# Second attention layer: image-token probabilities by a VectorE block transpose and four DMA transfers instead of TensorE transposes

### What is the reference?

```python
scores_t = jnp.einsum('bhsd,bhtd->bhst', q, k_t) * attn_scale
probs_t = jax.nn.softmax(scores_t, axis=-1)
text_out = jnp.einsum('bhst,bhtd->bhsd', probs_t, v_t)
...
attn_scores = jnp.einsum('bhsd,bhnd->bhsn', q, k_ip) * attn_scale
qsem = jnp.einsum('bhst,bte->bhse', probs_t, text_ehs)
qsem = _l2norm(qsem)
ip_n = _l2norm(ip_ehs)
sem = jnp.einsum('bhse,bne->bhsn', qsem, ip_n)
fused = attn_scores + SEM_SCALE * sem
probs_ip = jax.nn.softmax(fused, axis=-1)
probs_ip = probs_ip * spatial_mask[None, None, :, None]
ip_out = jnp.einsum('bhsn,bhnd->bhsd', probs_ip, v_ip)
...
out = text_out + IP_SCALE * ip_out
out = out @ W_out + b_out + residual
```

### Which lines change?

In the second layer the TensorE transposes of pip, the ScalarE copy out of PSUM and the three Newton steps go. GpSimd raises the squared norms to the power -0.5, scales the dot products by it and adds the attention scores. pip now holds 16 groups of 4 columns (head, row block); VectorE's block transpose turns 32 by 32 blocks of it into pipT, and four DMA transfers of 4 partitions each put these into rows 96 to 99 of pT: two are issued by SyncE, two by ScalarE. The norms of a unit are summed by one reduction instead of four. The last piece of the ip softmax stands first in VectorE's slot at lag 7; the value product moves from lag 7 to lag 8, behind the scores of its slot, and the output projection of the previous batch is arranged for that. The four ip rows of the values are loaded as one block, not per head.

```diff
-    PV_LAG = (6, 7)
+    PV_LAG = (6, 8)
...
+        pip = sb("pip", [P, HT * N_IP + BLK - N_IP])
+        pipT = sb("pipT", [P, HT, BLK])
...
+        pip_blocks = bass.AP(pip[:].tensor, pip[:].offset, [list(pip[:].ap[0]), [N_IP, HT], [1, BLK]])
...
+        def ip_unit(*a):
+            return of(*a, lag=7, count=G, stride=2, layers=(1,))
+        def outputs_of(slot, prev, has_cur):
+            if not has_cur:
+                return range(KC) if slot == G + 1 else ()
+            if prev == 0:
+                return [slot - G] if slot >= G else []
+            return {6: [0, 1], 7: [2], 8: [3], 9: [4]}.get(slot, [])
...
-                vip = values_ip.rearrange("(b n) (g j d) -> b n g j d", n=N_IP, j=HG, d=D)
-                for j in range(HG):
-                    rows = slice(WIN + j * N_IP, WIN + (j + 1) * N_IP)
-                    sp.dma_start(val[rows, :].rearrange("p (g j d) -> p g j d", j=HG, d=D)[:, :, j, :],
-                                 vip[b, :, :, j, :]).then_inc(valip_in, 16)
+                sp.dma_start(val[WIN:WIN_IP, :], values_ip.rearrange("(b n) c -> b n c", n=N_IP)[b]).then_inc(valip_in, 16)
+        def place_ip(queue, m, par, g, layer, blocks):
+            queue.wait_ge(pipT_done, G * (m - B) + g + 1)
+            rows = pT[(par * G + g) % 2][WIN:WIN_IP].rearrange("p h (t q r) -> p (h t) q r", t=NT, r=BLK)
+            for q in blocks:
+                queue.dma_start(rows[:, :, q, :], pipT[q * BLK:q * BLK + N_IP]).then_inc(ip_in, 16)
...
-        def refine_norm(pool, m, par, g, layer):
...
+        def ip_logits(pool, m, par, g, layer):
+            q = G * (m - B) + g
+            pool.wait_ge(norm_done, 2 * q + 2)
+            if not first(m - B, g):
+                pool.wait_ge(sem_done, q)
+            nc.gpsimd.tensor_tensor(rnorm[:], norm2[:], neg_half[:], ALU.pow).then_inc(rnorm_done, 1)
+            pool.wait_ge(rnorm_done, q + 1)
+            pool.wait_ge(dot_done, q + 1)
+            nc.gpsimd.tensor_tensor(dot[:], dot[:], rnorm[:].unsqueeze(2).to_broadcast([P, HT, N_IP]), ALU.mult).then_inc(sem_done, 1)
+            pool.wait_ge(sem_done, q + 1)
+            pool.wait_ge(att_done, 10 * (m - B) + 2 * g + 2)
+            if not first(m - B, g):
+                pool.wait_ge(pipT_done, q)
+            nc.gpsimd.tensor_tensor(logit[:], att[:, g].rearrange("p h t n -> p (h t) n"), dot[:], ALU.add).then_inc(logit_done, 1)
...
+                    if ip := ip_unit(n, par, cur, prev, slot):
+                        place_ip(sp, *ip, range(0, 2))
...
+                    if u := norm_unit(*a):
+                        copy_dot(*u)
+                    if v := ip_unit(*a):
+                        m, _, g, _ = v
+                        act.wait_ge(ip_step, 5 * (G * (m - B) + g) + 2)
+                        nc.scalar.activation(logit[:], logit[:], ACT.Exp, scale=SCALE).then_inc(ip_exp, 1)
+                    if (u := pv_unit(*a)) and u[3] == 0:
                         evac_o(*u)
-                    u = t_unit(*a)
-                    if u:
-                        m, mp, i, _ = u
+                    if u := t_unit(*a):
+                        m, mp, i, layer = u
                         g, hp = divmod(i, 2)
                         act.wait_ge(t_ready, 10 * m + i + 1)
+                        if layer == 1 and hp == 0 and not (isinstance(m, int) and m == B and g < 2):
+                            act.wait_ge(pv_ready, G * m + g - 1)
...
-                    if v := of(*a, lag=5, count=2 * G, layers=(1,)):
-                        copy_dot(*v, 1)
...
+                    if v := ip_unit(*a):
+                        place_ip(act, *v, range(2, P // BLK))
+                    if (u := pv_unit(*a)) and u[3] == 1:
+                        evac_o(*u)
...
+            def copy_dot(m, mp, g, layer):
+                q = G * (m - B) + g
+                act.wait_ge(prod_done, HG * q + HG)
+                if not first(m - B, g):
+                    act.wait_ge(logit_done, q)
+                nc.scalar.activation(dot[:], prod[:, :, L_TEXT:L], ACT.Copy).then_inc(dot_done, 1)
...
+            def context_product(m, mp, i, layer, hh):
 
                 g, hp = divmod(i, 2)
                 h = 2 * hp + hh
-                r = m - B
-                c = 20 * r + 2 * i + hh + 1
...
+                q = G * (m - B) + g
+                dve.wait_ge(g_ready, HG * q + h + 1)
+                if h == 0 and not first(m - B, g):
+                    dve.wait_ge(norm_done, 2 * q)
+                    dve.wait_ge(dot_done, q)
+                nc.vector.tensor_tensor(prod[:, h * NT:(h + 1) * NT, :], g_ps[:, :, 0:L], e_v[g][:, :, h, :],
+                                        ALU.mult).then_inc(prod_done, 1)
+            def context_norm(m, mp, g, layer):
+                q = G * (m - B) + g
+                dve.wait_ge(prod_done, HG * q + HG)
+                if not first(m - B, g):
+                    dve.wait_ge(rnorm_done, q)
+                nc.vector.tensor_reduce(norm2[:], prod[:, :, 0:L_TEXT], AX.X, ALU.add).then_inc(norm_done, 1)
+                dve.wait_ge(norm_done, 2 * q + 1)
+                nc.vector.tensor_scalar(norm2[:], norm2[:], EPS * EPS, None, ALU.max).then_inc(norm_done, 1)
 
             def ip_front(m, mp, g, layer):
-                two = (mp * G + g) % 2
-                r = m - B
-                c = 5 * (G * r + g)
-                dve.wait_ge(dotn_done, G * r + g + 1)
-                dve.wait_ge(att_done, 10 * r + 2 * g + 2)
-                for t in range(NT):
-                    last = nc.vector.scalar_tensor_tensor(out=fused[:, t], in0=att[:, g, t], scalar=SCALE, in1=dot[two][:, :, t, :],
-                                                          op0=ALU.mult, op1=ALU.add)
-                last.then_inc(ip_step, 1)
-                dve.wait_ge(ip_step, c + 1)
-                nc.vector.tensor_reduce(ip_max[:], fused[:], AX.X, ALU.max).then_inc(ip_step, 1)
-                dve.wait_ge(ip_step, c + 2)
-                nc.vector.tensor_tensor(fused[:], fused[:], ip_max[:].unsqueeze(3).to_broadcast([P, NT, HG, N_IP]),
+                q = G * (m - B) + g
+                dve.wait_ge(logit_done, q + 1)
+                nc.vector.tensor_reduce(ip_max[:], logit[:], AX.X, ALU.max).then_inc(ip_step, 1)
+                dve.wait_ge(ip_step, 5 * q + 1)
+                nc.vector.tensor_tensor(logit[:], logit[:], ip_max[:].unsqueeze(2).to_broadcast([P, HT, N_IP]),
                                         ALU.subtract).then_inc(ip_step, 1)
 
             def ip_back(m, mp, g, layer):
-                r = m - B
-                c = 5 * (G * r + g)
-                k = 2 * (G * r + g)
-                dve.wait_ge(ip_exp, G * r + g + 1)
-                nc.vector.tensor_reduce(ip_den[:], fused[:], AX.X, ALU.add).then_inc(ip_step, 1)
-                dve.wait_ge(ip_step, c + 4)
+                q = G * (m - B) + g
+                dve.wait_ge(ip_exp, q + 1)
+                nc.vector.tensor_reduce(ip_den[:], logit[:], AX.X, ALU.add).then_inc(ip_step, 1)
+                dve.wait_ge(ip_step, 5 * q + 3)
                 nc.vector.reciprocal(ip_den[:], ip_den[:]).then_inc(ip_step, 1)
-                dve.wait_ge(ip_step, c + 5)
-                nc.vector.tensor_tensor(ip_den[:], ip_den[:], mask_c[:].unsqueeze(2).to_broadcast([P, NT, HG]),
...
+                dve.wait_ge(ip_step, 5 * q + 4)
+                by_head = lambda a: a.rearrange("p (h t) -> p h t", h=HG)
+                nc.vector.tensor_tensor(by_head(ip_den[:]), by_head(ip_den[:]), mask_c[:].unsqueeze(1).to_broadcast([P, HG, NT]),
+                                        ALU.mult).then_inc(ip_step, 1)
+                dve.wait_ge(ip_step, 5 * q + 5)
+                if not first(m - B, g):
+                    dve.wait_ge(pipT_done, q)
+                nc.vector.tensor_tensor(pip[:, 0:HT * N_IP].rearrange("p (a n) -> p a n", n=N_IP), logit[:],
+                                        ip_den[:].unsqueeze(2).to_broadcast([P, HT, N_IP]), ALU.mult).then_inc(pip_done, 1)
+                dve.wait_ge(pip_done, q + 1)
+                if not first(m - B, g):
+                    dve.wait_ge(ip_in, 16 * (P // BLK) * q)
+                nc.vector.transpose(pipT[:], pip_blocks).then_inc(pipT_done, 1)
...
+                        context_product(*u, 1)
                     if u := norm_unit(*a):
-                        norm_seed(*u)
+                        context_norm(*u)
+                    if u := ip_unit(*a):
+                        ip_back(*u)
                     su = s_unit(*a)
                     if su:
                         softmax_front(*su)
-                    if not ipu and (u := pv_unit(*a)):
+                    if u := pv_unit(*a):
                         split_o_lo(*u)
                     if su:
                         key_sums(*su)
+                        key_sums_inverse(*su)
                     if u := of(*a, lag=4, count=2 * G, layers=(1,)):
-                        context_norm(*u, 0)
```

(188 more changed lines are left out.)

137 lines of the change are left out of this document (9 added, 128 removed).

### What does the profiler show before the change?

One profiled execution on the slowest core, in us unless ns is written; L12 is line 12 of the kernel. 1 busy time (PEld: TensorE's weight loads), 2 busy tenths in 40 slices (PEclk: granted clock), 3 DMA queues, 4 the chain that ended last, 5 costly groups with the idle time before them and its releaser, 6 DMA issues.

```text
span 1350.8 us, 24479 instructions
## 1 busy us (share of the span) xinstructions
PE 1269.6 (94%) x7925; PEld 1049.0 (78%) x7925; DVE 909.4 (67%) x1853; ACT 589.9 (44%) x980; POOL 442.1 (33%) x912
## 2 busy tenths in 40 slices
PE   7999988999999999999999899898998989989987
PEld 7999976777777777777877777787776877778764
DVE  3435456666666666666787787777877778788773
ACT  3324415444444444444444344454444444445442
POOL 1201014323232332423343434434434344344331
PEclk9999999999999999999999999999999999999999
DMA  8568721222131322334250211212112022020121
GB/s 262 175 250 257 284 66 53 68 86 91 53 109 42 110 83 60 103 99 142 76 156 22 82 37 44 77 39 69 49 42 78 23 66 68 28 84 19 47 71 40
DMA packets 93021, 121.80 MB, mean 90 GB/s; under 512 B 33323, under 2 KB 56859, under 8 KB 92639
## 3 DMA queue, kind: packets, MB, share of 16 engines
q1 hardware_dynamic: 88127, 98.24, 23.2%
q0 software_dynamic: 4768, 22.02, 4.9%
HBM read 82.95 MB, written 37.26 MB: 89 GB/s over the span
## 4 chain that ended last, share of the span: by engine, by line
PE 41%; issue 22%; POOL 16%; DVE 5%; ACT 1%; POOLq 1%; DVEq 0%; ACTq 0%
PE a_proj_ps L1184 23%; PE a_s_ps L1098 6%; PE a_t_ps L1118 6%; POOL a_e L728 4%; PE a_o_ps L1161 4%; POOL x_hl L720 3%; POOL a_yx L743 2%; POOL a_dot L752 2%; POOL a_y L747 2%; POOL a_yx L741 2%; POOL a_yx L745 2%; PE a_g_ps L1134 1%; DVE a_fused L1003 1%; PE a_o_ps L1143 1%; DVE a_prod L975 1%
## 5 line engine op out<-in xcount | busy, mean ns | idle before, releaser
L728 POOL TENSOR_TENSOR a_e<-a_e,a_den 128x616 f32<-128x616 f32 (+1 forms) x160 | 191.4, 1197 | 611.1 <-DVE a_den L958 611.1
L1184 PE MATMUL a_proj_ps<-x_hl,wq_hl 128*128 128x512 f32 x1200 | 308.9, 399 | 3.2 <-PEq L118 3.2
L1184 PE MATMUL a_proj_ps<-a_o_hl,wo_hl 128*128 128x512 f32 x1155 | 301.3, 400 | 4.1 <-DVE a_o_hl L931 4.1
L1184 PEld LDWEIGHTS a_proj_ps<-x_hl,wq_hl 128*128 128x128 f32 x1200 | 217.6, 189 | 53.2 <-issue 15.2
L1184 PEld LDWEIGHTS a_proj_ps<-a_o_hl,wo_hl 128*128 128x128 f32 x1155 | 207.5, 189 | 54.4 <-issue 13.4
L875 ACT ACTIVATE a_pT<-a_t_ps 96x1024 f32<-96x1024 f32 x160 | 162.9, 1018 | 103.1 <-PE a_t_ps L1118 103.0
L949 DVE TENSOR_REDUCE a_den<-a_e 128x8 f32<-128x616 f32 (+1 forms) x160 | 124.5, 778 | 116.3 <-ACT a_e L893 116.3
L1134 PEld LDWEIGHTS a_g_ps<-a_gm,a_pT 96*128 96x128 f32 x1280 | 166.2, 191 | 24.7 <-DVE a_prod L975 9.6
L941 DVE TENSOR_REDUCE a_row_max<-a_s_ps 128x8 f32<-128x616 f32 (+1 forms) x160 | 124.7, 779 | 88.3 <-PE a_s_ps L1098 88.3
L1098 PE MATMUL a_s_ps<-a_key_bd,a_q_hl 128*128 128x308 f32 x960 | 176.8, 320 | 4.0 <-DVE a_q_hl L1057 3.6
L1118 PEld LDWEIGHTS a_t_ps<-a_ident,a_e 128*96 128x96 f32 x1280 | 141.9, 129 | 47.7 <-issue 36.2
(11 more groups left out here) (100 smaller groups left out, 1223.8 us busy)
## 6 DMA issues: line engine op xcount, KB each, us to landing
a_res<-xT SPq DMA_DIRECT2D x40, 256.0 KB, 3.0
x1T<-a_outs SPq DMA_DIRECT2D x40, 256.0 KB, 3.1
a_xraw<-x1T SPq DMA_DIRECT2D x40, 256.0 KB, 2.7
a_xraw<-xT SPq DMA_DIRECT2D x35, 256.0 KB, 2.8
a_res<-x1T SPq DMA_DIRECT2D x35, 256.0 KB, 2.8
outT<-a_outs SPq DMA_DIRECT2D x35, 256.0 KB, 3.0
keys<-kst SPq DMA_DIRECT2D x20, 308.0 KB, 7.8
a_key_bd<-keys SPq DMA_DIRECT2D x320, 19.2 KB, 2.1
```

Source lines behind the costliest of these rows:

```text
L728: nc.gpsimd.tensor_tensor(v, v, r.unsqueeze(3).to_broadcast([P, 2, HG, keys_of(layer)]), ALU.mult).then_inc(prob_done, 1)
L1184: mm = nc.tensor.matmul(bank, w[:, a, k, c * P:(c + 1) * P], rhs[:, b, k, :], start=(k == 0 and a == b == 0), stop=(k == k_of - 1 and a == 1))
```

### What were the times without the change?

| | |
|---|---|
| median of 3 runs | 1354.68 us (1354.13 to 1356.21) |
| the profiled execution: its own time | 1352.72 us |
| its span in the profile | 1350.8 us |
| TensorE busy | 1269.6 us (94% of the span) |
| VectorE busy | 909.4 us (67%) |
| ScalarE busy | 589.9 us (44%) |
| GpSimd busy | 442.1 us (33%) |
| DMA | 121.80 MB, mean 90 GB/s |

### Faster or slower?

The edit cost 2.2% of the run time.

| | before | after |
|---|---|---|
| median | 1355.28 us (4 runs, 1354.13 to 1356.21) | 1384.77 us (4 runs, 1381.60 to 1390.09) |
| ratio, 95% interval | | 1.0222, 1.0189 to 1.0255 |
| span of the profiled execution | 1350.8 us | 1382.3 us |

A forecast was written before the change was run, and what follows sets the result against it. TensorE was taken to set the second layer's pace. Of at most 45.6 + 16 = 62 us won, 8 us for remaining waits and 3 us for the drain came off: 51 us, so about 1303 us, between 1288 and 1328.

The forecast's parts named there:

- The transposes and their wait leave TensorE: Second layer, TensorE: 45.6 us waiting for VectorE's softmax plus 40 x 0.40 = 16 us of transposes go, 62 us at most.
- The value product moves a whole slot later: End of the new ip chain: a DMA of about 2.1 us, covered by moving the value product a whole slot later.
- 8 us for value products that still wait: Taken off the gain: 8 us for value products still waiting, above all where SyncE reaches its transfer late behind other loads.
- The way to a slower end: ScalarE and SyncE issue late in order; 3.1 us replace 1.54 in 40 units, about 1417 us; chance of slower 0.08.
- VectorE stays under TensorE's load: VectorE drops four logit operations of 478 ns per unit and gains a transpose, so stays under TensorE's load.
- GpSimd's power operation takes about 2.7 us: One per unit where the Newton chain stood: estimated 2.7 us for 16 columns, from 5.5 us for 32.
- The drain is 3 us longer: End of the kernel: the last half drains one slot later, 3 us taken off the gain.

### Why was the prediction wrong?

The prediction was 1303 us; the kernel took 1384.77 us, beside 1355.28 us before.

**Main cause: SyncE issues its two ip transfers in order, behind a load of x that waits for GpSimd.** In slots 5 and 7 of the halves that load a next batch, the ip probabilities were transposed and ready (at 852.73 us in one of them), but SyncE stood at the x load until GpSimd had split the block whose buffer it overwrites (858.59), and issued the transfers at 859.29. TensorE's value product of the next slot waited 3.17 us for them. Of 40 value products 13 stopped so, for 34.6 us in all, and TensorE's granted clock fell with it (to 0.53 of full speed from 862 to 869 us, as that stop ended at 862.56). With SyncE's transfers moved to the front of its slot, and nothing else, no value product waited for a transfer and the kernel took 1327.8 us instead of 1384.8: the 57 us turn 2.2% slower into 1.8% faster than before. With them moved ahead of the x load, but still behind the loads of keys and values, it took 1330.6 us.

The Trainium skill, "DMA: Bandwidth & Descriptors", section "Issuing engines are not separate DMA queues", says that transfers of all issuing engines run on the same DMA engines, and that a second issuing engine saves only the time of issue, usually small beside the transfer. Here the issue was not small: SyncE's two took 1.44 us before that stop ended, and TensorE went on 1.8 us after them. What moved the time was when the issuing engine reached the instruction. On which DMA engines the transfers ran was not tested in these runs.

Point by point:

- *The transposes and their wait leave TensorE, at most 45.6 + 16 = 62 us.* They did leave it, and the bound was a little low. Where nothing stops it, TensorE is faster by more than that: with both orders mended (SyncE's transfers first, VectorE's Gram multiplication ahead of the key sums) the kernel took 1281.8 us beside 1351.0 us before, 69 us less. TensorE's busy time fell there by 30.6 us (1269.6 to 1239.0), where the sum had 16 us, taken from the start of one transpose to the next piece; the transposes' own busy time before was 26.1 us. The lower clock makes little of it (14 us of the second layer before, 10 us with both orders mended), and the rest is not traced.
- *The value product moves a whole slot later, which is more than the 2.1 us of a small DMA.* This is the step that failed. It set the landing against the slot and left out when the issue comes: 6.6 us after the data was ready in the stop above, with the landing still to follow. The slot did cover issue and landing where SyncE was free: in the last full half, which loads no x, SyncE issued 0.03 us after the transpose and TensorE did not stop.
- *8 us for value products that still wait, above all where SyncE is late behind other loads.* The right place and a wrong size, for the same reason: 34.6 us of waiting, and the clock beside it. TensorE was at the lower clock for 82 us of the second layer, against 14 before; half of the difference, about 34 us, is an estimate of its cost, for this wait and the one for the Gram multiplication (below) together. The prediction had no term for the clock.
- *The way to a slower end: every value product waits about 3.1 us, 1417 us.* Late transfers are what happened, from SyncE alone, with stops of 2.7 us on the mean (34.6 / 13), though in 13 products and not in 40. The chance of 0.08 for a slower kernel was too small: the order of SyncE's slot stood in the code, with the x load and its wait for GpSimd ahead of the transfers.
- *VectorE stays under TensorE's load.* Its load did fall, from 909 to 849 us, but the order counted. The ip chain now stands first in its slot, the Gram multiplication comes at its end, and TensorE waited 27.9 us for that. That was a second fault of the prediction, hidden behind the first: with the multiplication alone moved ahead of the key sums the kernel took 1376.5 us, only 8 us less, hardly clear of the noise, while the wait for the transfers grew to 62.1 us. With SyncE's order mended the same move took the kernel from 1327.8 to 1281.8 us.
- *GpSimd's power operation takes about 2.7 us.* It took 2.91 us, 40 times, and TensorE's waits name it nowhere.
- *The drain is 3 us longer.* From the end of the last full half to the end of the span it was 1350.8 - 1299.3 = 51.5 us before and 1382.3 - 1328.3 = 54.0 us after. Right.

For the clock, the rows say what TensorE did as it fell: it stopped for 3.17 us, and then nine projection matmuls took 4.21 us instead of 2.35. The Trainium skill, "TensorE: Matmul & The Clock Gate", section "HAM oscillation — how this bites in real kernels", describes a loop in which each wait for a transfer cools the array, so that the next piece of work starts at the lower clock. The same section of the Trainium skill charges half of the time spent there. This trace agrees on the cost: 85.3 us at the lower clock over the whole span, 41.7 us with SyncE's order mended, and the time fell by the lost wait and about half of that difference (34.6 + 21.8 = 56.4 of 57 us). Waits for a transfer are not all of it: with SyncE's order mended and no such wait left, the lower clock still held for 35 us of the second layer, and for 10 us once the Gram multiplication was moved ahead as well. Between the change and that last kernel lie 103 us: 34.6 us of waiting for the transfers, 27.7 us of waiting for the multiplication and half of 71.6 us less at the lower clock make 98 of them.

### What carries over to other kernels?

When work goes from a compute engine to a DMA, look up the queue that issues it: what stands before it in that queue's order, and what each of those instructions waits for. The landing time was the smaller part here (1.8 us after the end of the issue, against 6.6 us from the data to its start); a transfer that TensorE needs goes ahead of prefetches that wait for a buffer. And a cause that is mended alone may show nothing while another, later one absorbs the gain: here the same move of one VectorE instruction was worth about 8 us, hardly clear of the noise, before the queue was mended and 46 us after.

### What did the runs show of the hardware?

- SyncE issued its transfers in the order of its instructions: two whose data was ready at 852.73 us were issued at 859.29 us, behind a load of x that waited for GpSimd until 858.59 us.
- Issuing a DMA occupies the engine that issues it: 0.65 us for each of ScalarE's transfers of 4 partitions (1.33 us for two, 2.68 us for four), 0.72 us for each of SyncE's. With four in one slot ScalarE's exponential came 1.5 us after its data, and the kernel took 1405.7 us although ScalarE was idle for most of the span.
- GpSimd's power operation took 2.91 us for 128 x 16 elements, where a multiplication of 128 x 64 in the same chain took 0.30 us.
